# Graph network in four layers: target places loaded into registers eight at a time, residual and normalized rows of the third layer handled at other steps

## What was changed

`first_nodes` loads one or eight neighbouring entries of `base_row` into registers, without the check of their bounds. VectorE calls it for eight groups once in a quad, ahead of its first step, and every add takes its register from there; the spills of the quad's first step take the fifth entry, those of its third step still load one by themselves. The wait for a batch's codes moves behind the first spill add.

In the third layer SyncE asks for the residual rows of the next block at stage 2 of a block, and for the first block at the layer's start. TensorE turns the normalized rows at the end of stage 2 and not at its begin; the first product follows at the begin of stage 3, the second at its end. ScalarE's copy of the turned rows and VectorE's logits also move to stage 3. The function of the general path changes in the same way and is left out here.

```diff
@@ -468,12 +468,12 @@
                         sp.dma_start(wbuf[1][:, R1 * D:R1 * D + R1], gate_w.rearrange("r d -> d r")
                                      ).then_inc(weights_loaded, 16)
 
-            def fin_sp(layer, blk, stage):
+            def load_residual(blk):
+
                 b, half, j = blk
-                if layer == 2 and stage == 0:
-                    sp.wait_ge(hrow_ready, b + 1)
-                    rows = LAST_ROWS if isinstance(b, int) and b == NB - 1 else BS
-                    sp.dma_start(res[j % 2][0:rows, :], x[bass.ds(b * BS, rows), :]).then_inc(res_loaded[j % 2], 16)
+                sp.wait_ge(hrow_ready, b + 1)
+                rows = LAST_ROWS if isinstance(b, int) and b == NB - 1 else BS
+                sp.dma_start(res[j % 2][0:rows, :], x[bass.ds(b * BS, rows), :]).then_inc(res_loaded[j % 2], 16)
 
             def load_line(layer, i, half, par, j):
 
@@ -540,11 +540,13 @@
                         load_tiles(layer, i, half, par, u + 3)
                     elif one and one[0] == layer:
                         load_tiles(*one, u + 3 - STEPS)
-                    if fin:
-                        fin_sp(layer, quad_block(i - 2, u // 4), u % 4)
+                    if layer == 2 and fin and u % 4 == 2:
+                        load_residual(quad_block(i - 2, u // 4 + 1) if u // 4 < 3 else quad_block(i - 1, 0))
 
             def hybrid_layer(layer):
                 load_weights(layer)
+                if layer == 2:
+                    load_residual(quad_block(0, 0))
                 if layer == 0:
                     load_spill(0, 0, 0, 0)
                     load_codes(0, 0, 0, 0)
@@ -568,8 +570,8 @@
                     body(layer, i, i // 2, i % 2, True)
                 if layer < GATED:
                     write_rows(*late_fetch(layer))
-                for j in range(4):
-                    fin_sp(layer, quad_block(STEPS - 1, j), 0)
+                for j in range(1, 4 if layer == 2 else 1):
+                    load_residual(quad_block(STEPS - 1, j))
 
             def general_layer(layer):
                 load_weights(layer)
...
@@ -832,15 +834,17 @@
                 wait(act, multiplied, chunk_number(layer, b, 0) - 2)
                 nc.scalar.activation(h_t[buf][:, :], turn[:, 0:BS], ACT.Copy).then_inc(h_ready, 1)
 
+            def fin_middle(layer, blk, stage):
+                if stage == 3 and layer == 2:
+                    turned_norm(layer, blk)
+
             def fin_begin(layer, blk, stage, own):
                 if stage == 0:
                     relu_block(layer, blk, own)
                 if stage == 2 and layer >= 2:
                     norm_block(layer, blk)
-
-            def fin_middle(layer, blk, stage):
-                if stage == 2 and layer == 2:
-                    turned_norm(layer, blk)
+                if stage == 3 and layer == 2:
+                    keep_rows(layer, blk, 0)
 
             def fin_end(layer, blk, stage):
                 if layer < 2:
@@ -851,8 +855,8 @@
                 else:
                     if stage == 0:
                         root_block(layer, blk)
-                    if layer == 2 and stage >= 2:
-                        keep_rows(layer, blk, stage - 2)
+                    if layer == 2 and stage == 3:
+                        keep_rows(layer, blk, 1)
 
             def x_blocks(b):
                 for j in range(4):
@@ -939,16 +943,16 @@
                     keep_gather(*late_fetch(layer))
                 for j in range(4):
                     for stage in range(4):
+                        fin_middle(layer, quad_block(STEPS - 1, j), stage)
                         fin_begin(layer, quad_block(STEPS - 1, j), stage, BATCHES * ADDS * (layer + 1))
-                        fin_middle(layer, quad_block(STEPS - 1, j), stage)
                         fin_end(layer, quad_block(STEPS - 1, j), stage)
 
...
@@ -1251,44 +1256,60 @@
                 nc.vector.tensor_reduce(slot_gate[u % 2][:, :], own_gate[u % 2][:, :, :], AX.X, ALU.add
                                         ).then_inc(slot_gates_ready, 1)
 
-            def add_spill(layer, i, k, count):
-                start = dve.value_load(base_row[0:1, bass.ds(i * BG + SUPER * k, 1)], min_val=0, max_val=N_NODES - 1)
+            def first_nodes(i, g, groups):
+
+                _, starts = nc.values_load_multi_w_load_instructions(
+                    base_row[0:1, bass.ds(i * BG + g, groups)], engines=[mybir.EngineType.DVE],
+                    min_val=0, max_val=N_NODES - 1,
+                    skip_runtime_bounds_check_because="it is a node number that the edges name as their target")
+                return starts
+
+            def add_spill(layer, i, k, count, start):
                 dve.wait_ge(spill_summed, batch(layer, i) * PB + PT * (k + 1))
                 wait(dve, added, count)
                 at = sums[:, bass.ds(start, SWIN)]
                 nc.vector.tensor_tensor(at, at, window[:, 0:SWIN], ALU.add).then_inc(added, 1)
 
-            def add_group(layer, i, g, count):
-                o = g // 8
-                start = dve.value_load(base_row[0:1, bass.ds(i * BG + g, 1)], min_val=0, max_val=N_NODES - 1)
+            def add_group(layer, i, g, count, start):
                 if g % 8 == 0:
-                    dve.wait_ge(w_done, batch(layer, i) * 4 + (o + 1))
+                    dve.wait_ge(w_done, batch(layer, i) * 4 + (g // 8 + 1))
                 wait(dve, added, count)
                 at = sums[:, bass.ds(start, WIN)]
                 nc.vector.tensor_tensor(at, at, w_ps[:, g % 8 * WIN:(g % 8 + 1) * WIN], ALU.add).then_inc(added, 1)
 
-            def add_before(layer, i, u):
+            def add_before(layer, i, u, starts):
 
                 if u >= 2:
-                    add_spill(layer, i, u // 2 - 1, adds_before(layer, i, u))
+                    k = u // 2 - 1
+                    start = starts[4] if u % 4 == 0 else first_nodes(i, SUPER * k, 1)[0]
+                    add_spill(layer, i, k, adds_before(layer, i, u), start)
                 elif not (isinstance(i, int) and i == 0):
-                    add_spill(layer, i - 1, SB - 1, adds_before(layer, i, u))
-
-            def add_groups(layer, i, u):
+                    add_spill(layer, i - 1, SB - 1, adds_before(layer, i, u), starts[4])
+
+            def add_groups(layer, i, u, starts):
 
                 count = adds_before(layer, i, u) + (1 if u % 2 == 0 else 0)
-                for a in range(4 if u % 4 < 2 else 0):
+                for a in range(4 if u % 4 < 2 and starts else 0):
                     if u >= 4:
-                        add_group(layer, i, u // 4 * 8 - 8 + u % 4 * 4 + a, count + a)
-                    elif not (isinstance(i, int) and i == 0):
-                        add_group(layer, i - 1, 24 + u * 4 + a, count + a)
+                        add_group(layer, i, u // 4 * 8 - 8 + u % 4 * 4 + a, count + a, starts[u % 4 * 4 + a])
+                    else:
+                        add_group(layer, i - 1, 24 + u * 4 + a, count + a, starts[u * 4 + a])
+
+            def last_starts(i, u):
+
+                if u >= 4:
+                    return first_nodes(i, u // 4 * 8 - 8, 8)
+                return None if isinstance(i, int) and i == 0 else first_nodes(i - 1, 24, 8)
 
             def body(layer, i, half, par, final):
                 now, one = buffer(layer, par), following(layer, i, half, par, 1)
-                dve.wait_ge(codes_loaded[now], uses(layer, half, par) * 16 + 16)
                 for u in range(STEPS):
+                    if u % 4 == 0:
+                        starts = last_starts(i, u)
                     if u % 2 == 0:
-                        add_before(layer, i, u)
+                        add_before(layer, i, u, starts)
+                    if u == 0:
+                        dve.wait_ge(codes_loaded[now], uses(layer, half, par) * 16 + 16)
                     find_codes(layer, i, now, u)
                     rows = fetched(layer, i, half, par, u)
                     if rows:
@@ -1299,7 +1320,7 @@
                         first_spills(*one)
                     elif u % 2 == 1 and u < STEPS - 1:
                         find_spills(layer, i, now, u // 2 + 1)
-                    add_groups(layer, i, u)
+                    add_groups(layer, i, u, starts)
                     if final:
                         fin(layer, quad_block(i - 2, u // 4), u % 4)
 
@@ -1328,9 +1349,10 @@
                     if layer + 1 == GATED:
                         gate_slots(*late_fetch(layer))
                 count = adds_before(layer, BATCHES, 0)
-                add_spill(layer, BATCHES - 1, SB - 1, count)
+                starts = first_nodes(BATCHES - 1, 24, 8)
+                add_spill(layer, BATCHES - 1, SB - 1, count, starts[4])
                 for g in range(24, BG):
-                    add_group(layer, BATCHES - 1, g, count + g - 23)
+                    add_group(layer, BATCHES - 1, g, count + g - 23, starts[g - 24])
```

(18 more changed lines are left out.)

## The program it belongs to

```python
def _rgcn_layer(h, W, src, dst, rel, norm, activation):
    t = jnp.einsum('nd,rdo->rno', h, W)
    msg = t[rel, src] * norm
    agg = jax.ops.segment_sum(msg, dst, num_segments=N_NODES)
    return agg if activation is None else activation(agg)

# h = rgcn(relu) -> rgcn(relu) -> rgcn(none), weights W_in, W_hid, W_out
x = _layernorm(x + h)
h_all = jnp.einsum('ni,rio->rno', x, weight)
score = _sigmoid((x @ gate_weight.T)[src, rel] + gate_bias[rel, 0])
h = jax.ops.segment_sum(score[:, None] * h_all[rel, src], dst, num_segments=N_NODES)
x = _layernorm(x + jax.nn.relu(h + bias))
```

## The kernel as it stood

| | |
|---|---|
| time, median of 3 runs | 6942.19 us (6941.6 to 6946.93) |
| the profiled execution | 6937.83 us, its span 6936.0 us |
| busy TensorE matmul / weight load | 4916.9 us (71%) / 4280.6 us (62%) |
| busy VectorE / ScalarE / GpSimd | 46% / 35% / 39% |
| granted TensorE clock, mean of the span | 0.803 |
| 3000 to 3200 us (second layer) | clock 0.89, TensorE busy 158.34 us, DMA share 0.59 |
| 4500 to 4700 us (third layer) | clock 0.75, TensorE busy 136.10 us, DMA share 0.45 |
| 5900 to 6100 us (last layer) | clock 0.77, TensorE busy 145.25 us, DMA share 0.52 |

### Its profile

The page is one execution under the profiler, slowest core; times in us unless marked ns, Lnnn a source line. Parts: engine busy times, 40 slices in busy tenths (PEclk is TensorE's granted clock), DMA queues, the critical chain, the costliest instruction groups (busy, mean ns, idle before and its releaser), DMA issues. The chain is left out here.

```text
span 6936.0 us, 128029 instructions
## 1 busy us (share of the span) xinstructions
PE 4916.9 (71%) x32615; PEld 4280.6 (62%) x32615; DVE 3184.7 (46%) x8619; ACT 2402.8 (35%) x7489; POOL 2720.1 (39%) x2761
## 2 busy tenths in 40 slices
PE   4655557877778777777787766666666677777776
PEld 2333347766767676766676666656666476666675
DVE  8999974333334343333343333333333344444444
ACT  1111123333334333333343344443444433333332
POOL 0000015544445454444453533333334254444443
PEclk7666678899899888888887877777777687777777
DMA  2111136656556565565665544444444355555554
GB/s 56 40 41 41 40 98 187 184 176 183 176 179 199 161 185 178 175 181 173 182 187 154 166 130 135 132 137 131 135 132 142 102 176 153 158 152 155 152 159 108
DMA packets 698864, 993.97 MB, mean 143 GB/s; under 512 B 137689, under 2 KB 463608, under 8 KB 698136
## 3 DMA queue, kind: packets, MB, share of 16 engines
q1 hardware_dynamic: 568056, 707.96, 31.6%
q0 software_dynamic: 87104, 178.43, 12.1%
q10 hardware_dynamic: 42976, 99.56, 4.3%
HBM read 596.92 MB, written 385.44 MB: 142 GB/s over the span
## 5 line engine op out<-in xcount | busy, mean ns | idle before, releaser
L675 POOL DMA_INDIRECT gathered<-table,rows_now x2720 | 2691.4, 989 | 3358.8 <-PE banks L1607 2208.1
L1584 PE MATMUL banks<-code_hot,tiles 128*128 128x128 f32 x8704 | 1524.7, 330 | 494.4 <-DVE code_hot L1214 252.2
L1584 PEld LDWEIGHTS banks<-code_hot,tiles 128*128 128x128 f32 x8704 | 1340.6, 235 | 523.5 <-issue 270.0
L1268 DVE TENSOR_TENSOR sums<-sums,banks 128x16 f32 x2176 | 373.5, 172 | 2023.2 <-DVE sums L1268 949.5
L1607 PE MATMUL banks<-spill_hot,gathered 128*128 128x64 f32 x5440 | 871.0, 298 | 590.0 <-DVE sums L1259 406.3
L900 ACT ACTIVATE g_out<-banks,scales 128x128 f32<-128x128 f32 x3264 | 930.7, 369 | 906.3 <-PE banks L1563 840.6
L1607 PEld LDWEIGHTS banks<-spill_hot,gathered 128*128 128x128 f32 x5440 | 823.6, 222 | 638.1 <-DVE sums L1259 433.9
L908 ACT ACTIVATE acc_sb<-banks 128x256 f32<-128x256 f32 x1088 | 422.0, 388 | 1209.2 <-PE banks L1584 1207.1
L1406 PE MATMUL banks<-wbuf,h_t 128*98 128x384 f32 (+2 forms) x1408 | 703.8, 590 | 61.7 <-ACT rows_out L801 26.7
L1214 DVE TENSOR_TENSOR code_hot<-iota,codes 128x512 f32<-128x512 f32 x1088 | 743.0, 683 | 5.2 <-issue 5.2
L1563 PE MATMUL banks<-h_odd,src_hot 98*128 98x128 f32 (+1 forms) x4352 | 728.9, 321 | 1.6 <-issue 1.0
(11 more groups left out here) (162 smaller groups left out, 3194.9 us busy)
## 6 DMA issues: line engine op xcount, KB each, us to landing
fetched_rows<-g_out SPq DMA_DIRECT2D x1088, 256.0 KB
tiles<-fetched_rows SPq DMA_DIRECT2D x1088, 256.0 KB
src_line<-cell_src SPq DMA_DIRECT2D x272, 392.0 KB
table<-rows_out ACTq DMA_DIRECT2D x192, 392.0 KB
gathered<-table,rows_now POOLq DMA_INDIRECT x2720, 3.4
table<-rows_out ACTq DMA_DIRECT2D x64, 245.0 KB
res<-in_x SPq DMA_DIRECT2D x126, 49.0 KB
h_odd<-hrow ACTq DMA_DIRECT2D x64, 49.0 KB
```

The source lines that it names most:

```text
L675: nc.gpsimd.indirect_dma_start(gathered[:, s, :], None, tables[layer % 2][0:NPAD * R0, :], bass.IndirectOffsetOnAxis(ap=rows_now[now][:, k ...
L1268: nc.vector.tensor_tensor(at, at, w_ps[:, g % 8 * WIN:(g % 8 + 1) * WIN], ALU.add).then_inc(added, 1)
L1584: last = nc.tensor.matmul(acc[:, at:at + CODES], tiles[:, u % TILES, a, :], code_hot[u % 2][:, a, :], start=(a % 2 == 0), stop=(a % 2 == 1))
```

## Timing with the edit

Faster: a run takes 21.2% less time than it did.

The kernel after takes 5469.24 us (median of 4 runs, 5463.89 to 5480.43) against 6941.9 us before: ratio 0.7885, 95% interval 0.7864 to 0.7907.

The account below looks back on a forecast made before the run. The prediction took VectorE's queue, with a load and check before each add, to pace TensorE. Gains of 490 (first two layers), 465 (third) and 170 us (last), less 25 for traffic, gave 5,840 us, range 5,640 to 6,130.

Parts of the forecast that it names:

- VectorE's queue paces TensorE: Where the change acts: adds 0.92 us apart fall to 0.3, freeing 5 us of VectorE per quad, against TensorE's slack of 4.2.
- the next code_hot: Second-layer quad: it stands behind four adds in VectorE's queue, and TensorE waits 1.45 us for it.
- A quad of the first two layers takes 18.55 us and will lose 3.6: First two layers: 3.6 us less per quad, x 68 quads x 2 layers = 490 us.
- a floor of 14.3: Second-layer quad: 14.3 us of its 18.55 counted as TensorE's chain at full clock.
- the slot gates keep part of it: Last layer: gates keep part of what the adds give back; an estimated 2.5 x 68 = 170 us gained.
- The third layer loses 465 us: Third layer: a quad falls from 26.64 to about 19 us, 7.5 x 62 = 465 us less.
- the waits named: Third-layer quad: VectorE's 2.87 us for residual rows and TensorE's 3.63 for normalized rows go; waits at turn and sigmoid come.
- More traffic per microsecond gives 25 us back: Whole kernel: more DMA and gather traffic per microsecond returns some 25 us of the gain.
- the predicted 1,125: All four layers: summed gain of 1,125 us, before some 25 us given back to traffic.
- The strongest rival of the prediction: First two layers: denser matmuls granted only 1.2 GHz, quad 28 us, kernel about 7,620 us; chance of slower 0.03.

## Review

### Why the time fell by more than was predicted

The main cause of the measured 1,473 us is the register work between VectorE's adds. Before, each of the 2,176 adds of a group to sums was preceded by a load of its own (0.31 us) and a check of its bounds, and the adds, 0.17 us long, came 0.92 us apart. After, they come 0.30 us apart. The change of VectorE alone made the kernel before 1,299 us faster (6,944 to 5,645 us). The check and the number of loads share it: with every place loaded by itself but unchecked the adds came 0.64 us apart and the whole kernel took 6,111 us, between 6,866 us (every place also checked) and 5,469 us.

Step by step, what the prediction said and what came:

- VectorE's queue paces TensorE, and with the change the adds come 0.3 us apart. Right: 0.92 to 0.30 us. The path was mostly another than the one named. The prediction had TensorE wait for the next code_hot; in the first two layers only 56 us of waits are put down to that, and 291 us to the spill add, for which TensorE's next spill matmuls wait and which stands behind all eight adds of a quad. After the change no spill matmul of these two layers waits for it any more.
- A quad of the first two layers takes 18.55 us and will lose 3.6. This step failed. The layers lost 375 and 393 us over 68 quads each, 5.6 us a quad. The quad that I read was one of the short ones: the typical one took 20.3 us, and the two layers lasted 1,355 and 1,385 us, 20.1 us a quad on average, a figure that the division of a layer's length by 68 would have given. Part of the spread is in the loads: one in five took more than 0.45 us, mostly about 0.6 or 1.35 us and not 0.31, so that the adds stood 1.02 us apart in the mean. Eight times the fall of this mean, 1.02 to 0.31 us, is an estimated 5.7 us a quad, close to the 5.6 that came. And I held back 0.65 us over a floor of 14.3 that the typical quad after undercut (13.6 us; one of some 60 us at each layer's end brings the average to 14.5). Missed here: 278 us.
- In the last layer the slot gates keep part of it, which leaves 2.5 us a quad. This step failed too: 365 us, 5.4 us a quad, nearly as much as in the first two layers. What the gates kept was not measured apart; the term had no row behind it, and I had priced the adds and not the clock. TensorE's busy time fell there from 1,005 to 811 us with the same matmuls, as the granted clock went from 0.78 to 0.94, and its idle time from 386 to 215 us. Missed: 195 us.
- The third layer loses 465 us (62 quads of 7.5 us), to about 19 us a quad. Too much: it lost 342 us, 5.0 us for each of its 68 quads, and its typical quad takes 20.6 us. The direction and the waits named were right: the residual rows ended no wait any more, and a short wait between turn and product (0.45 us) and one behind the sigmoid (1.20 us) came. Not counted was a wait of 1.6 to 1.9 us in stage 2 for the spill add behind reciprocal, normalization and one more load; after it eight matmuls took 1.63 us and not 1.11, and the clock of this layer is only 0.80. Missed: 123 us the other way.
- More traffic per microsecond gives 25 us back. The DMA share rose from 0.61 to 0.83 in the first layer, and TensorE's waits that the traces put down to tiles and gathered rows rose from 9 to 36 us over the whole kernel. That is about the size said; what these waits cost in time was not tried, and the layers' times above hold it already.

278 + 195 - 123 = 350 us is what the layers gave beyond the predicted 1,125; with the 25 us taken off for traffic it is 375. The profiles' layers gave 1,475 us and the medians 1,473, and the forecast was rounded down by 2 us: that leaves the 371 us.

How much of the gain is clock? The matmuls of the four layers took 503 us less with the same instructions; TensorE's idle time fell by 972 us. That idle time lowers the clock, and does not just go along with it, was shown on the kernel before: with 12 useless products a quad put into TensorE's waits in the first two layers (419 us of work) the granted clock rose from 0.90 and 0.88 to 0.94, the kernel's own products took 974 and 971 us instead of 1,056 and 1,087, and the kernel became 62 us faster. In the third and the last layer this was not tried. The granted clock is a mean of two levels, 1.2 and 2.4 GHz: behind a wait the same eight matmuls took 2.0 us, in the unbroken quads after 1.11 us. The Trainium skill, TensorE: Matmul & The Clock Gate, section "Part 1: The HAM clock gate", has this as a rule: "the default state is throttled, and activity releases the throttle". The traces of this case agree: 0.94 with the waits filled, 0.90 and 0.88 without. The strongest rival of the prediction, that denser matmuls would be granted 1.2 GHz, had the sign wrong: with the change the clock of the first two layers rose from 0.90 and 0.88 to 0.97.

The moves in the third layer are worth 78 us by themselves (49 to 106 us by the interval) and 175 us on top of the fast adds (5,645 to 5,469 us). By themselves they took TensorE's waits for the turned rows away (206 to 8 us in that layer), but it then waited 207 us there for the spill add behind the slow adds; with fast adds these waits are 78 us. The other way round, with fast adds and no moves, VectorE's waits for the residual rows grew from 206 to 349 us.

What stays open: how the 755 us of the check split into its register operation (0.19 us), its assertion (0.02 us) and the gaps beside them was not tried, nor why some loads take 0.6 or 1.35 us. In the run with useless products the first two layers together took 96 us less than before, and the third, which had none, 35 us more. That is not explained; two profiles of the same code in a layer differed by 21 and 24 us, so part of it may be spread.

### What to carry to other kernels

An engine at 46% busy can still set the pace: look at its queue's register loads, checks and waits between short dependent instructions, and multiply the pitch, not the duration, by their number. Load indices several at a time and ahead of the wait that they stand behind. When TensorE's waits go, count its matmuls again at the clock of an unbroken stretch, and take the mean of a whole layer, not one round, as the time before. Name the wait that is largest in the sum over the layer, as the one in the quad at hand can be the smaller.

### What was not expected of the hardware

- A load of eight neighbouring places into registers took 0.6 us typically (0.599 in the median of 272) and one of a single place 0.31 us: eight cost twice one, not eight times.
- Single loads were not constant: of 2,720 before, 538 took more than 0.45 us, 119 of them over 0.9 us with a median of 1.35 us.
- Useless work made a kernel faster: 1,632 products in TensorE's waits (two matmul records each), 419 us of busy time, and the time fell by 0.8% (ratio 0.9916, 0.9891 to 0.9941).
- The first layer ran at a DMA share of 0.83 and 249 GB/s, against 0.61 and 181 GB/s before, and in the whole kernel TensorE's waits put down to tiles and gathered rows rose only from 9 to 36 us.
